# Mamba stage of a four-stage kernel: B by DMA, u in PSUM, the D term as a matmul, z later, preparation in single blocks

## The chip, the cores and the metric

The kernel runs on one core of a Trainium2 chip. The metric is the device time of one execution in microseconds. The numbers of the profile come from one execution of the kernel under the hardware profiler. TensorE is PE in its rows, VectorE is DVE, ScalarE is ACT, GpSimd is POOL, SyncE is SP.

## What is computed

Four stages run on x of 1 x 4096 x 256, each wrapped as `x = x + layernorm(stage(layernorm(x)))`: a Mamba block with a small feed-forward, a ternary feed-forward, an attention over 16 heads, and a mixture of experts. The change touches the Mamba block alone. Cut to what matters:

```python
xz = einsum('bld,ed->ble', x, in_proj_w);  xs, z = split(xz, 2)     # 512 channels each
xs = silu(causal_conv(xs, conv_w, 4 taps) + conv_b)
dt_r, B, C = x_proj(xs)                                             # 16, 16, 16 columns
dt = softplus(dt_r @ dt_proj_w.T + dt_proj_b);  A = -exp(A_log)
h = exp(dt * A) * h + dt * B * xs          # for each of 512 channels x 16 states, over 4096 times
y = sum_over_states(h * C) + D * xs
out = out_proj(y * silu(z))
```

## The kernel before

Time is cut into 8 chunks of 512 columns, the 512 channels into 4 blocks of 128 partitions. A chunk has 32 steps (`STEPS`): step k handles state k % 16 for two channel blocks, 0 and 1 in steps 0 to 15, 2 and 3 in steps 16 to 31. All engines walk through the same loop, `mamba_chunks`: for each step they run `state` (the recurrence), then `post` (the finish of a half, and of the chunk before, called "late"), then `pre` (the preparation of the next chunk, spread over the steps). Each engine's order is the order in which the code is written; semaphores join them. The first chunk's preparation runs ahead of the loop, on its own.

In one step VectorE forms `dBx = u * B` for two blocks (L402, u = dt * xs, with B spread over all partitions in a PSUM bank) and runs two scans over time (L407, `h = dA * h + dBx`). ScalarE supplies `dA = exp(dt * A)` (L332), GpSimd keeps the last column and multiplies h by C in place (L250), and TensorE adds the product to the sum Y over states, as an identity matmul of h into PSUM (`add_up`, L527). h, dA and C have 4 slots (`NR`), so the scan of step k waits until step k-4 is in Y.

B gets to all partitions by TensorE: VectorE splits the 32 rows of B and C into three bf16 parts (five instructions, L382 to L387, after step 21), and `spread_b` (L513) multiplies them by a matrix of ones, two steps ahead of VectorE, into one of two banks. C goes through DRAM: SP stores it at step 24 and loads it in each step, 256 KB broadcast to 128 partitions (L207).

`gate` closes a half of the chunk (after step 17, and after step 1 of the next): two instructions add D * xs to Y (L416), one multiplies by silu(z) (L422). After step 2 TensorE runs the output projection in one burst (L551) and VectorE adds it to X after step 3 (L434).

The preparation `pre` of the next chunk: statistics at step 1, transposes at 5, input projection of xs two blocks at a time at 7 and 11 (L448), convolution as 4 matmuls a block at 9 and 13 (L457), z at 15 and 17, x_proj at 19, dt at 22 and 24 (L507), softplus at 25 to 28, u at 29 and 3 on GpSimd (L238).

## Time and profile before

| | us |
|---|---|
| median of 3 runs | 5552.42 (5550.19 to 5553.8) |
| the profiled execution | 5550.15, its span 5548.5 |
| Mamba stage in the span: first product of chunk 0, end of the last X add | 83.13, 1235.6 |
| VectorE busy between 83 and 1236 | 1015.7 of 1153 |
| TensorE busy there, granted clock | 896.3, 0.91 of full |
| ScalarE, GpSimd busy there | 526.7, 709.9 |

The engine that is busy for most of a stretch bounds it, unless its idle time is caused by another: then both stand in the sum. A granted clock of 1.00 is TensorE at 2.4 GHz, 0.50 at 1.2 GHz, and values between are means over a window. The stages after 1236 are the same code before and after.

### The profile page before, as it was taken

The numbers are of one execution on the slowest core, as the hardware profiler recorded it, in microseconds if no ns is written. First come the engines' busy times: TensorE is split into PE (matmuls) and PEld (weight loads), VectorE is DVE, ScalarE is ACT, GpSimd is POOL, SyncE is SP. The second block draws the span as 40 slices with busy tenths as digits, with TensorE's granted clock in tenths as the row PEclk, the third lists the DMA queues.
The fourth block names the chain that finished last, engine by engine and source line by source line (L and its number), as shares of the span: only waits on it lengthen the run. The fifth ranks groups of instructions, "written<-read, shape, count | busy, mean of one in ns | idle before, by whom it ended". The sixth has DMA issues, their size and how long they took to land. (4 is left out here: it accounts for less than half of the span.)

```text
span 5548.5 us, 86198 instructions
## 1 busy us (share of the span) xinstructions
PE 4558.4 (82%) x21250; PEld 2166.3 (39%) x21250; DVE 4717.8 (85%) x8427; ACT 3513.6 (63%) x8386; POOL 1328.3 (24%) x1850
## 2 busy tenths in 40 slices
PE   6777788859678899899898998989989981389995
PEld 2333333326564233333333333333333320278885
DVE  4888888986555999999999999999999987677777
ACT  4444444522343899999999999989999980123331
POOL 3666666653101011111111111111111113110000
PEclk8899998999889899999999999999999995589998
DMA  2112212120003001011110110101101001000000
GB/s 83 57 59 56 59 57 59 59 74 27 10 0 103 11 13 15 4 14 15 13 15 4 14 15 13 14 4 14 15 13 15 3 3 34 0 20 11 11 9 31
DMA packets 151048, 145.39 MB, mean 26 GB/s; under 512 B 77283, under 2 KB 113638, under 8 KB 147062
## 3 DMA queue, kind: packets, MB, share of 16 engines
q1 hardware_dynamic: 149894, 140.41, 10.9%
q8 instruction: 168, 2.75, 0.2%
q14 instruction: 266, 2.18, 0.1%
q10 hardware_dynamic: 720, 0.05, 0.0%
HBM read 119.18 MB, written 21.23 MB: 25 GB/s over the span
## 5 line engine op out<-in xcount | busy, mean ns | idle before, releaser
L1457 DVE TENSOR_REDUCE a_neg_c<-a_S 128x1 f32<-128x512 f32 x4096 | 2492.9, 682 | 50.2 <-PE a_S L1507 43.4
L1431 ACT ACTIVATE a_S<-a_S,a_neg_c 128x512 f32<-128x512 f32 (+3 forms) x2304 | 1516.6, 662 | 104.9 <-DVE a_neg_c L1457 100.8
L1507 PE MATMUL a_S<-a_k,a_q 96*128 96x512 bf16 x4096 | 1291.4, 395 | 228.2 <-ACT a_S L1431 160.0
L1441 ACT ACTIVATE a_prob<-a_B 128x512 f32<-128x512 f32 (+3 forms) x2304 | 1311.1, 597 | 142.5 <-PE a_B L1521 141.0
L1521 PE MATMUL a_B<-a_q,a_k 99*128 99x512 bf16 (+3 forms) x2304 | 796.6, 368 | 63.2 <-ACT a_prob L1441 42.1
L1507 PEld LDWEIGHTS a_S<-a_k,a_q 96*128 96x128 bf16 x4096 | 345.4, 99 | 1121.0 <-ACT a_S L1431 878.2
L407 DVE TENSOR_TENSOR_SCAN m_h<-m_dA,m_h_end,m_dBx 128x512 f32<-128x512 f32 x512 | 626.5, 1266 | 29.8 <-ACT m_dA L332 25.9
L1393 POOL TENSOR_TENSOR a_prob<-a_prob,a_keep 128x128 f32<-128x128 f32 x512 | 227.3, 454 | 1714.3 <-ACT a_prob L1441 1710.0
L250 POOL TENSOR_TENSOR m_h<-m_h,m_crep 128x1024 f32<-128x1024 f32 x256 | 602.3, 2353 | 37.8 <-POOL m_h_end L246 1.9
L1431 ACT ACTIVATION_READ_ACCUMULATOR a_S<-a_S,a_neg_c 128x1 f32 x2304 | 557.7, 242 | 0.0
L527 PE MATMUL m_Y<-m_h,ident 128*128 128x512 f32 x1024 | 536.4, 652 | 4.3 <-POOL m_h L250 4.3
L1533 PE MATMUL a_zacc<-a_prob,a_vh 128*32 128x512 f32 x3584 | 494.5, 625 | 2.1 <-ACT a_prob L1441 0.3
L1521 PEld LDWEIGHTS a_B<-a_q,a_k 99*128 99x128 bf16 x2304 | 224.3, 99 | 560.9 <-issue 406.5
L332 ACT ACTIVATE m_dA<-m_dt,m_a_neg 128x512 f32<-128x512 f32 x512 | 330.2, 712 | 156.8 <-DVE m_h L407 151.6
L402 DVE TENSOR_TENSOR m_dBx<-m_u,m_B 128x512 f32<-128x512 f32 x512 | 325.7, 683 | 27.7 <-PE m_B L513 23.3
L513 PE MATMUL m_B<-m_bc,spread 96*128 96x512 bf16 x256 | 104.9, 415 | 260.8 <-DVE m_dBx L402 260.4
L527 PEld LDWEIGHTS m_Y<-m_h,ident 128*128 128x128 f32 x1024 | 213.8, 210 | 198.0 <-issue 175.5
L1923 ACT ACTIVATE e_gate<-e_G 128x512 f32<-128x512 f32 x144 | 86.0, 597 | 323.2 <-PE e_U L1964 323.2
L1949 DVE SCALAR_TENSOR_TENSOR Y<-e_O,combine,Y 128x256 f32<-128x256 f32 x576 | 238.2, 477 | 0.2 <-PE e_O L1975 0.2
L1942 DVE TENSOR_TENSOR e_inter_low<-e_inter,e_inter_high 128x512 fp32r<-128x512 f32 x144 | 103.3, 717 | 107.1 <-ACT e_inter_high L1926 107.1
L513 PEld LDWEIGHTS m_B<-m_bc,spread 96*128 96x128 bf16 x256 | 25.0, 98 | 405.6 <-DVE m_dBx L402 252.0
L1938 DVE TENSOR_TENSOR e_inter<-e_gate,e_U 128x512 f32<-128x512 f32 x144 | 99.2, 689 | 77.2 <-ACT e_gate L1923 73.7
(302 smaller groups left out, 6237.8 us busy)
## 6 DMA issues: line engine op xcount, KB each, us to landing
m_crep<-c_states SPq DMA_DIRECT2D x256, 256.0 KB, 3.1
parts<-p_parts SPq DMA_DIRECT2D x48, 256.0 KB, 2.5
a_q<-parts SPq DMA_DIRECT2D x96, 128.0 KB, 6.4
a_k<-parts SPq DMA_DIRECT2D x96, 128.0 KB, 7.1
X<-in_L_attn_x SPq DMA_DIRECT2D x4, 1024.0 KB, 14.0
tail_x<-in_x_tiles SPq DMA_DIRECT2D x8, 512.0 KB, 3.9
z<-a_z SPq DMA_DIRECT2D x16, 256.0 KB, 4.5
o_z<-z SPq DMA_DIRECT2D x8, 512.0 KB, 3.9
```

Of the source, the lines that this page charges most:

```text
L250: nc.gpsimd.tensor_tensor(h[:, slot], h[:, slot], crep[:, slot:slot + 1, :].broadcast_to([P, HALF, CH]), ALU.mult).then_inc(g_ready, 1)
L332: nc.scalar.activation(dA[:, k % NR, j, :], dt[:, b, m, :], ACT.Exp, scale=a_neg[:, m, ds_of(k):ds_of(k) + 1]).then_inc(dA_ready, 1)
L402: nc.vector.tensor_tensor(dBx[:, j, :], u[:, m, :], B[k % 2][:], ALU.mult).then_inc(b_used, 1)
L407: nc.vector.tensor_tensor_scan(h[:, slot, j, :], dA[:, slot, j, :], dBx[:, j, :], h_end[:, ds_of(k), m:m + 1], ALU.mult, ALU.add).then_inc ...
L527: last = nc.tensor.matmul(Y[:, j, :], ident[:], h[:, k % NR, j, :], start=(ds_of(k) == 0), stop=(ds_of(k) == DS - 1))
L1431: nc.scalar.activation(ps, ps, ACT.Exp, bias=neg_c[:, b, i, c:c + 1], accum_out=sums_c[:, b, i, c:c + 1]).then_inc(low_summed, 1)
L1441: nc.scalar.activation(prob[:, x % RING, 0:w], ring_bank("block", x)[:, 0:w], ACT.Exp).then_inc(prob_ready, 1)
L1457: nc.vector.tensor_reduce(neg_c[:, b, i, c:c + 1], S[S_BANK[x]][:], AX.X, ALU.max, negate=True).then_inc(unit_max, 1)
L1507: nc.tensor.matmul(S[S_BANK[x]][:], q[0:QK_ROWS, b, i * P:(i + 1) * P], k[0:QK_ROWS, b, c * KC:(c + 1) * KC], start=True, stop=True).then_ ...
L1521: nc.tensor.matmul(ring_bank(kind, x)[:, 0:w], k[:, b, kb * P:(kb + 1) * P], q[:, b, g * CH:g * CH + w], start=True, stop=True).then_inc(b ...
L1533: last = nc.tensor.matmul(zacc[col:col + VW, :], vh[:, b, kb, :], prob[:, j % RING, :], start=(kb < TPC * (g + 2)), stop=False)
L1949: last = nc.vector.scalar_tensor_tensor(Y[:, tok(c, t), :], O[b][:, t, :], combine[:, tok(c, t), bass.ds(e, 1)], Y[:, tok(c, t), :], ALU.m ...
```

## The change

- B is no longer split and spread by TensorE. ScalarE copies B, C and dt_r in one instruction, SP stores B and C together and loads B per step as it loads C (`brep`, 4 slots), one step ahead of the state (`LEAD`).
- u is copied into two PSUM banks `U` by an identity matmul at steps 15 and 31 (`copy_u`); VectorE's product reads U and brep.
- D * xs is a matmul with a diagonal matrix `skips` that opens the sum Y; `gate` is one multiplication per block, after steps 2 and 18.
- The z projection leaves the preparation: TensorE does it at steps 1 and 2 of its own chunk, ScalarE copies it at 3 and 4 and takes silu at 16.
- Projection and convolution go block by block (steps 9 to 16), the output projection in two halves at steps 3 and 4, and X is added after step 6.

```diff
 # SP
+                def spread_b(k, i, b):
+                    wait_past(sp, b_used, (i * STEPS + k - NR + 1) * HALF)
+                    sp.dma_start(brep[:, k % NR], bc_dram[b, ds_of(k)].partition_broadcast(P)
+                                 ).then_inc(brep_ready[k % NR], 16)
                 def state(k, i, b):
+                    if k + LEAD < STEPS:
+                        spread_b(k + LEAD, i, b)
                     wait_past(sp, g_ready, i * STEPS + k - NR + 1)
...
 # VectorE
-                        own.done(nc.vector.tensor_copy(bc3[:, b], W[0][0:SPLIT * BC, :]))
...
-                        nc.vector.tensor_tensor(dBx[:, j, :], u[:, m, :], B[k % 2][:], ALU.mult).then_inc(b_used, 1)
+                        if ds_of(k) == 0:
+                            dve.wait_ge(u_copied, (i * HALF + k // DS) * HALF + j + 1)
+                        nc.vector.tensor_tensor(dBx[:, j, :], U[:, j, :], brep[:, slot, :], ALU.mult).then_inc(b_used, 1)
...
-                        last = nc.vector.scalar_tensor_tensor(Y[:, j, :], xs[:, b, m, :], skip_d[:, m:m + 1],
-                                                              Y[:, j, :], ALU.mult, ALU.add)
...
-                    nc.vector.tensor_tensor(xs[:, b, cols], Y[:], zs[:, b, cols], ALU.mult).then_inc(y_gated, 1)
+                        nc.vector.tensor_tensor(xs[:, b, m], Y[:, j], zs[:, b, m], ALU.mult).then_inc(y_gated, 1)
...
-                    if k == 1 and late is not None:
+                    if k == 2 and late is not None:
                         gate(late, late_b, 1)
-                    elif k == 17 and i is not None:
+                    elif k == DS + 2 and i is not None:
                         gate(i, b, 0)
...
 # TensorE
+                def copy_u(part, i):
+                    pe.wait_ge(u_ready, i * HALF + part + 1)
+                    for j in range(HALF):
+                        wait_past(pe, b_used, (i * STEPS + part * DS - 1) * HALF + j + 1)
+                        nc.tensor.matmul(U[:, j, :], ident[:], u[:, HALF * part + j, :], start=True, stop=True
+                                         ).then_inc(u_copied, 1)
+                def add_up(k, i, b):
+                    if ds_of(k) == 0:
+                        for j, m in enumerate(ms_of(k)):
+                            wait_past(pe, y_gated, (i * HALF + k // DS - 1) * HALF + j + 1)
+                            nc.tensor.matmul(Y[:, j, :], skips[:, m, :], xs[:, b, m, :], start=True, stop=False)
...
                 def post(k, i, b, late, late_b):
+                    if k in (1, 2) and i is not None:
+                        for m in (0, 1) if k == 1 else (2, 3):
...
+                            into_work(m, 1, zp_ready)
+                    elif k in (3, 4) and late is not None:
+                        q = k - 3
+                        pe.wait_ge(y_gated, (late + 1) * ND)
```

TensorE at the head of a chunk in the loop, before. L513 spreads B for a later step, L527 adds a step to Y, L551 is the output projection; L73 and L523 are waits and registers.

```order
L73 ISA
L513 MATMUL m_B1<-m_bc3,spread 128x512
L523 REGISTER_ALU
L527 MATMUL m_Y<-m_h,ident 128x512 x2
L73 ISA
L513 MATMUL m_B0<-m_bc3,spread 128x512
L73 REGISTER_ALU
L527 MATMUL m_Y<-m_h,ident 128x512 x2
L547 REGISTER_ALU
L551 MATMUL m_W0<-w_out,m_xs 128x256 x8
L551 MATMUL m_W1<-w_out,m_xs 128x256 x8
```

The same place after the change. L499 adds a step to Y, L436 is the z projection, L496 the D term.

```order
L499 MATMUL m_Y<-m_h,ident 128x512 x2
L523 ISA
L436 MATMUL m_W0<-m_xnT,w_in 128x512 x2
L436 MATMUL m_W1<-m_xnT,w_in 128x512 x2
L73 ISA
L496 MATMUL m_Y<-m_xs,m_skips 128x512
L73 REGISTER_ALU
L496 MATMUL m_Y<-m_xs,m_skips 128x512
L497 ISA
L499 MATMUL m_Y<-m_h,ident 128x512 x2
L525 ISA
L436 MATMUL m_W0<-m_xnT,w_in 128x512 x2
```

The spreads are gone, the z projection stands on both sides of the D term, and the D term's first matmul waits for the gate of the half before; the output projection follows further down, with sums between its halves.

VectorE around the gate of the second half, before: L416 and L422 are the gate, L402 a product.

```order
L413 ISA
L416 SCALAR_TENSOR_TENSOR m_Y<-m_xs,skip_d,m_Y 128x512 x2
L419 ISA
L422 TENSOR_TENSOR m_xs<-m_Y,m_zs 128x1024
L73 REGISTER_ALU
```

And after: L410 is the gate, L395 the product, L400 a scan.

```order
L400 SCALAR_TENSOR_TENSOR m_h<-m_dA,m_h_end,m_dBx 128x512
L406 ISA
L410 TENSOR_TENSOR m_xs<-m_Y,m_zs 128x512 x2
L73 ISA
L395 TENSOR_TENSOR m_dBx<-m_U,m_brep 128x512 x2
```

Three instructions became two, and they stand one step later.

## Rows read from the trace of the kernel before

**Rows 1.** Busy time by engine, clock and DMA in the Mamba loop (windows).

```profile
core 0: us, PE busy (x) PEld busy (x) DVE busy (x) ACT busy (x) POOL busy (x), PEclk, DMA share, GB/s
83.00:1236.00 1153.00, 896.25 (x2150) 394.79 (x2150) 1015.70 (x1193) 526.71 (x749) 709.93 (x556) 0.91 0.20 58
```

**Rows 2.** Costliest groups of the page: GpSimd's product with C.

```profile
L250 POOL TENSOR_TENSOR m_h<-m_h,m_crep 128x1024 f32<-128x1024 f32 x256 | 602.3, 2353 | 37.8 <-POOL m_h_end L246 1.9
```

**Rows 3.** Timeline of VectorE; columns: start, duration, engine, line, instruction, idle before.

```profile
482.57 1.27 DVE L402 TENSOR_TENSOR m_dBx<-m_u,m_B 128x512 f32<-128x512 f32 x2
...
486.11 1.27 DVE L402 TENSOR_TENSOR m_dBx<-m_u,m_B 128x512 f32<-128x512 f32 x2
...
495.39 2.27 DVE L392 SCALAR_TENSOR_TENSOR m_dt<-m_dt,m_soft 128x2048 f32<-128x2048 f32 x1
...
518.17 1.42 DVE L416 SCALAR_TENSOR_TENSOR m_Y<-m_xs,skip_d,m_Y 128x512 f32<-128x512 f32 x2 [1.76 <-PE m_Y L527]
...
520.76 1.40 DVE L359 BATCH_NORM_STATS2 m_stats<-X 128x6 f32 x4
...
522.50 1.27 DVE L402 TENSOR_TENSOR m_dBx<-m_u,m_B 128x512 f32<-128x512 f32 x2
...
535.47 1.29 DVE L434 TENSOR_TENSOR X<-m_xn,m_W 128x512 f32 x2 [5.82 <-PE m_W L551]
...
611.27 0.66 DVE L382 CAST m_bc<-m_W 96x512 bf16<-96x512 f32 x1
...
614.83 1.29 DVE L402 TENSOR_TENSOR m_dBx<-m_u,m_B 128x512 f32<-128x512 f32 x2
```

**Rows 4.** What VectorE waited for from 60 to 1260: total, times, longest.

```profile
DVE X L434 <- PE m_W L551: 48.6, 8, 8.7
...
DVE m_Y L416 <- PE m_Y L527: 31.3, 11, 4.8
DVE m_h L407 <- ACT m_dA L332: 25.9, 26, 4.0
DVE m_dBx L402 <- PE m_B L513: 23.3, 14, 3.3
```

**Rows 5.** Timeline of TensorE, head and middle of chunk 3.

```profile
523.82 0.61 PE L513 MATMUL m_B<-m_bc,spread 96*128 96x512 bf16 x1 [5.68 <-DVE m_dBx L402]
...
527.63 7.68 PE L551 MATMUL m_W<-w_out,m_xs 128*128 128x256 f32 x32
...
543.50 1.04 PE L468 MATMUL m_W<-ident,m_xn 128*128 128x128 f32 x8
...
554.23 1.88 PE L527 MATMUL m_Y<-m_h,ident 128*128 128x512 f32 x4
555.95 0.38 PE L513 MATMUL m_B<-m_bc,spread 96*128 96x512 bf16 x1
...
557.88 7.03 PE L457 MATMUL m_W<-m_raw,m_taps 128*128 128x512 f32 x16
```

**Rows 6.** Windows at that head and near the end of chunk 7.

```profile
524.00:528.00 4.00, 4.00 (x6) 1.87 (x6) 4.00 (x5) 0.00 (x0) 2.09 (x5) 0.50 0.00 0
528.00:532.00 4.00, 4.00 (x18) 3.43 (x17) 1.65 (x2) 0.00 (x0) 3.86 (x4) 0.89 0.24 66
...
1190.00:1220.00 30.00, 18.26 (x42) 6.84 (x42) 28.18 (x32) 6.59 (x10) 21.88 (x18) 1.00 0.17 53
```

**Rows 7.** Timeline of the first preparation and the loop's first product.

```profile
41.59 7.03 PE L448 MATMUL m_W<-m_xnT,w_in 128*128 128x512 f32 x16
...
63.76 5.48 PE L507 MATMUL m_W<-m_dtr,w_dt 16*128 16x512 f32 x6 [2.57 <-DVE m_bc L387]
...
83.13 1.29 DVE L402 TENSOR_TENSOR m_dBx<-m_u,m_B 128x512 f32<-128x512 f32 x2 [2.46 <-POOL m_u L238]
```

**Rows 8.** Timeline of VectorE at the end of the stage.

```profile
1223.01 1.41 DVE L416 SCALAR_TENSOR_TENSOR m_Y<-m_xs,skip_d,m_Y 128x512 f32<-128x512 f32 x2 [4.83 <-PE m_Y L527]
...
1234.33 1.28 DVE L434 TENSOR_TENSOR X<-m_xn,m_W 128x512 f32<-128x512 f32 x2 [8.66 <-PE m_W L551]
```

**Rows 9.** DMA issues from 83 to 1230: count, KB each, median us to landing.

```profile
m_crep<-c_states SPq DMA_DIRECT2D x252, 256.0 KB, 3.1
```

More of the change, by code:

```diff
@@ L27 @@
 BC = 2 * DS
-XP = SPLIT * BC + DTR
+XP = BC + DTR
 LN_EPS = 1e-5
@@ L235, in product @@
                     pool.wait_ge(xs_ready, c + 1)
-                    wait_past(pool, b_used, ((c - 1) * STEPS + (part + 1) * DS) * HALF if not isinstance(c, int) or c else 0)
+                    wait_past(pool, u_copied, ((c - 1) * HALF + part + 1) * HALF if not isinstance(c, int) or c else 0)
                     cols = slice(HALF * part, HALF * (part + 1))
@@ L326, in pre, with post @@
                         own.close(S_PRE)
+                def post(k, i, b, late, late_b):
+                    if i is None:
+                        return
+                    if k in (3, 4):
+                        for m in (0, 1) if k == 3 else (2, 3):
+                            act.wait_ge(zp_ready, i * ND + m + 1)
+                            nc.scalar.copy(zs[:, b, m, :], W[m % 2][:]).then_inc(z_copied, 1)
+                    elif k == 16:
+                        act.wait_ge(z_copied, i * ND + ND)
+                        nc.scalar.activation(zs[:, b], zs[:, b], ACT.Silu).then_inc(z_ready, 1)
                 def decay(k, i, b):
@@ L443, in _, with into_work @@
                 pe.wait_ge(w_first, 16 * 2)
-                def into_work(c, m, half):
+                def into_work(m, half, ready):
                     for q in range(KD):
@@ L510, in spread_b @@
-                def spread_b(k, c, b):
-                    pe.wait_ge(bc_ready, c + 1)
-                    wait_past(pe, b_used, (c * STEPS + k - 1) * HALF)
-                    nc.tensor.matmul(B[k % 2][:], spread[:, ds_of(k), :], bc3[:, b], start=True, stop=True
-                                     ).then_inc(b_spread, 1)
-                def spread_first(c, b):
-                    pe.wait_ge(spread_ready, 1)
-                    for k in range(2):
-                        spread_b(k, c, b)
@@ L521, in add_up @@
-                def add_up(k, i):
+                                pe.wait_ge(x_dbl_ready, c + 1)
+                            elif m >= 2:
+                                pe.wait_ge(v_ready, c * ND + m - 1)
+                            nc.tensor.matmul(W[(m + 1) % 2][:], w_dt[BC:XP, m * P:(m + 1) * P],
+                                             x_dbl[BC:XP, b], start=True, stop=True).then_inc(dtp_ready, 1)
+                def copy_u(part, i):
+                    pe.wait_ge(u_ready, i * HALF + part + 1)
+                    for j in range(HALF):
+                        wait_past(pe, b_used, (i * STEPS + part * DS - 1) * HALF + j + 1)
+                        nc.tensor.matmul(U[:, j, :], ident[:], u[:, HALF * part + j, :], start=True, stop=True
+                                         ).then_inc(u_copied, 1)
@@ L535, in state @@
+                    if k == DS - 1:
+                        copy_u(1, i)
+                    elif k == STEPS - 1 and (not isinstance(i, int) or i + 1 < NCH):
+                        copy_u(0, i + 1)
                     if k >= 2:
-                        add_up(k - 2, i)
+                        add_up(k - 2, i, b)
                     elif not isinstance(i, int) or i > 0:
-                        add_up(STEPS + k - 2, i - 1)
+                        add_up(STEPS + k - 2, i - 1, 1 - b)
                 def post(k, i, b, late, late_b):
@@ L2024, in host_arrays @@
     c = np.ascontiguousarray
-    spread = np.zeros((SPLIT * BC, BC, P), np.float32)
-    for r in range(BC):
-        for s in range(SPLIT):
-            spread[s * BC + r, r, :] = 1
     xp = g["L0_attn_x_proj_w"].T
@@ L2071, in host_arrays @@
         "ident": np.eye(P, dtype=np.float32),
-        "spread": c(spread[:, :DS]).reshape(SPLIT * BC, DS * P),
     }
```

211 lines of the change are left out of this document (82 added, 129 removed).

## The prediction, made before the changed kernel was run

> **What bounds the kernel now.** I read the windows first. From 83 to 1236 us the Mamba loop has VectorE busy for 1015.7 of 1153 us, TensorE for 896.3, GpSimd for 709.9, ScalarE for 526.7 [rows 1]. So VectorE bounds the loop, and TensorE is near enough to decide what VectorE's other 137 us are. The waits of VectorE say it: it waits for the output projection (48.6 us), for the sum Y before a gate (31.3), for dA (25.9) and for a spread B (23.3) [rows 4]. The first, second and fourth are TensorE's, and dA is late where ScalarE had stood behind TensorE's preparation. The timeline then gives the prices.
>
> A steady step of VectorE starts every 3.54 us (482.57 to 486.11). Beside the steps a chunk costs it: a gate 2.59 us (518.17 to 520.76), statistics 1.74 (520.76 to 522.50), the bf16 split of B 3.56 (611.27 to 614.83), dt 2.27 with some 0.1 of overlap, so 2.2, and the two X additions 1.29 with 0.1 of overlap, so 1.2 [rows 3]. Check against the trace: from the first product at 83.13 [rows 7] to the end of the last scan, 1223.01 less its 4.83 of waiting, 1218.2 [rows 8], is 1135.1 us. In it stand 256 steps (906.2), 15 gates (38.9), 7 statistics (12.2), 7 splits (24.9), 7 dt (15.4), 7 X additions (8.4): 1006.0. The listed waits of this stretch are 129.1 less the last two, 4.83 and 8.66: 115.6 [rows 4, 8]. Left are 13.5 us of small restarts and unlisted waits. The account closes within 1.2%.
>
> **What leaves VectorE.** The split, 7 x 3.56 = 24.9 us. Of each gate, two additions of D * xs: what stays is two multiplications with one PSUM input on 128x512, the same form and size as the X addition pair, 1.29, so 1.3 per gate and 15 x 1.3 = 19.5 less [rows 3]. The product reads U in PSUM and brep in SBUF where it read u in SBUF and B in PSUM: one input from each memory as before. The trace has no product with these sides exchanged. I take the present 0.64 (half of the 1.27 pair); the gate's first instruction, which also mixes the memories, takes 1.42 the pair, 0.07 more each [rows 3], and I keep 0 to +0.07 over 512 products, 0 to 36 us, for the range. No row suggests a gain. VectorE's own work becomes 906.2 + 15 x 1.3 (19.5) + 12.2 + 15.4 + 8.4 = 961.7 us.
>
> **What TensorE gains and loses.** Its price for one fp32 matmul of 512 columns is 0.86 us: a sum of two takes 554.23 to 555.95, 1.72, and the eight of two convolutions 7.03 with the tail [rows 5]. Per chunk 32 spreads go (0.22 each, the 1.93 between 555.95 and 557.88 less a sum of 1.71 [rows 5], so 7 us), four copies of u and four D terms come (8 x 0.86 = 6.9 us). Its work does not shrink. What changes is what waits for it: no product of VectorE does any more, only the scan (step k-4 must be in Y), the gates, the X addition and, through ScalarE, dA.
>
> The stretch to look at runs from one gate (after step 2) to the next (after step 18). TensorE cannot start Y again before the first half of the first gate, and the second gate needs step 15 in Y. In between it has in its queue: D terms 1.7, sums of steps 0 to 15 (16 x 1.72 = 27.5), two z blocks 3.4, the output projection (7.68 with part of it at half clock [rows 5], so 6.9 at full), transposes 1.0, four projections 6.9, four convolutions 13.8, copy of u 1.7: 63.0 us. VectorE in the same stretch has 0.65 + 16 x 3.54 + 1.2 = 58.5 us. So TensorE is late by 4.5 us even at full clock. Queued one behind the other, it shows as a wait of the scans of steps 5 and 6 and of the X addition, and the rest at the gate after step 18.
>
> Clock: TensorE idles before this stretch. Its last sum of the chunk before is done some 4.6 us after VectorE's step 31 (GpSimd's 2.35 [rows 2] and 0.3 around it, then 1.72), two z blocks take it to 8.0, and the gate's first half comes at 3.54 + 3.54 + 1.74 + 3.54 + 0.65 = 13.0: 5 us idle. Before, after 5.68 us idle at 523.82 [rows 5], the clock was 0.50 until 528 and 0.89 in the next 4 us [rows 6], so low for about 5.1 us from the start, which costs half of that, 2.6 us. I take this. The wait per chunk is then 7.1 us, in chunks 1 to 6: 42.6.
>
> The trace has a thin stretch that bears on the quiet steps 23 to 31, where only sums are left: from 1190 to 1220 TensorE is busy for 18.3 of 30 us, at clock 1.00 [rows 6]. So I expect it to come to the head at full clock.
>
> A rule speaks against the change here: by the Trainium skill, "TensorE: Matmul & The Clock Gate" (What's actually happening), the low clock is the default and activity lifts it, so that matmuls taken out of a thin stretch would leave it low. By that rule TensorE would come to the head slow and rival B would hold, about 5450 instead of 5422.
>
> Chunk 0 has no gate or output projection at its head. From the product of step 7 on, TensorE has nine sums, four projections, four convolutions and the copy, 15.5 + 6.9 + 13.8 + 1.7 = 37.9 us, against VectorE's twelve steps less the 6.4 after which step 7 is multiplied by C: 36.1. Wait 1.8. Chunk 7 has only the head: 17.3 us of D terms, three sums, z and output projection, and 2.6 for the clock, against 0.65 + 4 x 3.54 = 14.8: about 5. I take 4.5, since its idle is shorter. Waits in all 42.6 + 1.8 + 4.5 = 48.9. Of the 13.5 small restarts, most of which stood with waits, I keep 4.
>
> Other moved steps cost nothing, by these covers. The copy of u at step 31 needs VectorE's products of that step, and two scans, 2.4 us, hide the 0.9 of each block; if TensorE were still behind by more than 1 us, the next product would wait. ScalarE takes two more table loads a chunk, beside 527 of 1153 us busy [rows 1]. GpSimd's u waits for the copy instead of the products; it comes 4 and 12 steps before its copy. SP's queue: the load of B for step k+1 stands ahead of the load of C for step k and waits for the products of step k-3, so it is issued three steps early and lands in 3.1 us as C does [rows 9], 9.4 us before use. DMA share goes from 0.20 [rows 1] to 0.4. The store stands at step 24 as before, its wait is now ahead of B's first load at step 31, some 25 us later.
>
> **Ahead of the loop and behind it.** The z projection, 7.03 us of TensorE before x_proj, goes (6.9). The wait for the split (2.57) and one of two copies (0.5) go [rows 7]. Two copies of u come before the first product: one block at half clock 1.7 and a handover of 0.3. Net 8.0 us: the first product at 75.1. At the end the gate loses 1.3 and the first X addition (0.6) goes under the second half of the projection: 17.4 us from the last scan to 1235.6 become 15.4 [rows 8].
>
> **The sum.** 75.1 + 961.7 + 48.9 + 4 + 15.4 = 1105.1 against 1235.6: 130.5 us less. On the profiled execution, 5550.15 (span 5548.5), that is 5419.6; it lies 2.3 below the median 5552.42, so the median becomes about 5422.
>
> **Rivals.**
> A. TensorE doesn't hold VectorE up: its queue drains at the pace of the steps. For it: VectorE may be held a little at each of several places and TensorE's work overlaps. Against: 63.0 over 58.5 is an account of rows. 5422 - 49 = 5373.
> B. TensorE is later than counted: the clock stays low for another 6 us of the head, or ScalarE, held at a copy, holds up dA. For: ScalarE's 25.9 us [rows 4]. Against: preparation in single blocks cuts the longest burst between two sums from 6.9 us to 3.4. 3 to 5 us more in seven chunks: about 5450.
> C. The product with exchanged memories takes 0.07 us more, as the gate's instruction does: 5422 + 36 = 5458.
> D. Slower than before: the loads of B arrive late. Twice 256 KB a step on one queue; if transfers queued so that each landed over 12.5 us after issue (3.1 + 9.4), every step would wait, and at 0.51 us a step beyond, 13.0 us, 256 steps would give back the 130 us. At 14 us the time is 5422 + 256 x 1.5 = 5806. Against: 3.1 us now at a DMA share of 0.20.
>
> **How the numbers follow.** Forecast 0.63, A 0.09, B 0.16, C 0.08, D 0.03, and 0.01 for a gain that is lost elsewhere. The range from 5388 to 5458 takes in the forecast with a clock that is not low (2.6 x 7 = 18 less) and a little of A, and all of B and C. A measurement of this kernel tells about 0.2% (11 us) from no change. Faster 0.96, same 0.01, slower 0.03.
>
> **What would show it.** In the changed profile: steady steps of 3.54 us; a product of 0.68 us (C: 0.75); gates of 1.3; first product near 75, last X addition near 1105. The waits of VectorE should be for TensorE alone: scans 5 and 6, the X addition, the gate after step 18, some 49 us in all, no wait for brep, U or dA. Clock 0.5 for about 5 us behind each head gate. TensorE without a gap from the head gate to the gate after step 18. I am wrong if VectorE waits for a DMA, if those waits are under 25 or over 80 us, or if steady steps change.

## The result and the profile after

The changed kernel takes 5426.53 us (median of 4 runs, 5417.64 to 5433.41). The kernel before, run beside it, takes 5551.31. The ratio is 0.9774 with a 95% interval from 0.9757 to 0.9791, so 2.3% faster. The prediction on record was 5422 with a range from 5388 to 5458. Run again (a0, below) the kernel takes 5420.81 and the ratio is 0.9793, with an interval [0.9772, 0.9813] that reaches just past 2% faster.

The profiled execution took 5433.41 us (span 5431.7). First its window over the loop, which answers to [rows 1]; behind the length stand busy time and instructions of TensorE, its weight loads, VectorE, ScalarE and GpSimd, then the granted clock, the DMA share and GB/s.

```profile
75.00:1110.00 1035.00, 869.62 (x2031) 376.94 (x2029) 965.12 (x1140) 547.09 (x756) 711.04 (x557) 0.95 0.42 130
```

VectorE is busy for 965.1 us, where the account gave it 961.7 in the loop; what is left beside it is 70 us where it was 137. TensorE's busy time fell by only 27 us. From the page, the groups for the scan, GpSimd's product with C and VectorE's product with B (busy and mean ns, then idle time before), and the loads of B:

```profile
L400 DVE TENSOR_TENSOR_SCAN m_h<-m_dA,m_h_end,m_dBx 128x512 f32<-128x512 f32 x512 | 625.6, 1264 | 31.9 <-PE m_Y L499 18.6
...
L253 POOL TENSOR_TENSOR m_h<-m_h,m_crep 128x1024 f32<-128x1024 f32 x256 | 603.1, 2356 | 37.8 <-POOL m_h_end L249 1.9
...
L395 DVE TENSOR_TENSOR m_dBx<-m_U,m_brep 128x512 f32<-128x512 f32 x512 | 327.2, 684 | 10.4 <-PE m_U L488 6.5
...
m_brep<-bc_states SPq DMA_DIRECT2D x256, 256.0 KB, 3.2
```

The product with exchanged memories has a mean of 684 ns; a pair of them takes 1.27 us, as before [rows 3]. So rival C (0.07 more) is out. The load of B lands in 3.2 us at twice the DMA share, and no wait of VectorE names it: rival D is out. GpSimd's product kept its 2.35 us [rows 2].

What VectorE waited for from 60 to 1140 us (total, times, longest), which answers to [rows 4]:

```profile
DVE m_h L400 <- PE m_Y L499: 18.6, 15, 1.7
DVE m_xs L410 <- PE m_Y L499: 18.0, 8, 4.8
DVE m_h L400 <- ACT m_dA L340: 12.4, 12, 1.5
DVE X L422 <- PE m_W L535: 9.3, 9, 3.8
...
DVE m_dBx L395 <- PE m_U L488: 6.5, 9, 4.7
...
DVE m_dBx L395 <- issue: 3.8, 2, 2.0
...
DVE m_h L400 <- DVE m_dBx L395: 0.8, 4, 0.2
```

The waits for the output projection fell from 48.6 us to 9.3, of which 6.6 stand at the stage's end. The gates' wait for Y fell from 31.3 to 18.0, the wait for dA from 25.9 to 12.4, and none for a spread B is left. New is that the scan waits for Y, 18.6 us where it was 2.3.

The timeline of VectorE shows the first product (predicted at 75.1), the head of chunk 4 with its waits of 1.5 us behind a gate, the gate after step 18 in chunks 0 and 4, and the end of the stage, which answers to [rows 8] (start, duration, engine, line, instruction, idle before):

```profile
71.17 0.70 DVE L395 TENSOR_TENSOR m_dBx<-m_U,m_brep 128x512 f32<-128x512 f32 x1 [4.66 <-PE m_U L488]
...
143.22 1.29 DVE L410 TENSOR_TENSOR m_xs<-m_Y,m_zs 128x512 f32<-128x512 f32 x2 [1.83 <-PE m_Y L499]
...
593.78 1.27 DVE L410 TENSOR_TENSOR m_xs<-m_Y,m_zs 128x512 f32<-128x512 f32 x2
...
605.17 2.45 DVE L400 TENSOR_TENSOR_SCAN m_h<-m_dA,m_h_end,m_dBx 128x512 f32<-128x512 f32 x2 [1.51 <-ACT m_dA L340]
...
610.34 2.45 DVE L400 TENSOR_TENSOR_SCAN m_h<-m_dA,m_h_end,m_dBx 128x512 f32<-128x512 f32 x2 [1.53 <-PE m_Y L499]
...
659.43 1.29 DVE L410 TENSOR_TENSOR m_xs<-m_Y,m_zs 128x512 f32<-128x512 f32 x2 [1.89 <-PE m_Y L499]
...
1095.39 1.29 DVE L410 TENSOR_TENSOR m_xs<-m_Y,m_zs 128x512 f32<-128x512 f32 x2 [4.83 <-PE m_Y L499]
...
1103.94 0.69 DVE L422 TENSOR_TENSOR X<-m_xn,m_W 128x512 f32<-128x512 f32 x1 [2.77 <-PE m_W L535]
```

The stage ends at 1104.63 (1103.94 + 0.69), 131.0 us earlier than before (1235.6). From the first product to the end of the last scan (1095.39 - 4.83 = 1090.56) it takes 1019.4 us. TensorE at the sum of step 7 in chunk 0, and then in that head of chunk 4, which answers to [rows 5]:

```profile
104.92 1.98 PE L499 MATMUL m_Y<-m_h,ident 128*128 128x512 f32 x4 [1.55 <-POOL m_h L253]
...
594.50 3.61 PE L496 MATMUL m_Y<-m_xs,m_skips 128*128 128x512 f32 x4 [4.72 <-DVE m_xs L410]
...
657.51 1.88 PE L499 MATMUL m_Y<-m_h,ident 128*128 128x512 f32 x4
660.17 1.98 PE L496 MATMUL m_Y<-m_xs,m_skips 128*128 128x512 f32 x4 [0.78 <-DVE m_xs L410]
```

In chunk 4 it stands idle for 4.72 us before the head, takes 3.4 us (594.50 to 597.94) for D terms of 1.7 (half clock), and from there has no gap until the sums of step 15 are done at 659.2. In chunk 0 it still waits for GpSimd at 104.92 and has no gap from there until the sums of step 15 are done at 143.0. The windows of the head of chunk 4, to be held against [rows 6], show the granted clock third from the end; 1.00 is 2.4 GHz, 0.50 is 1.2:

```profile
576.00:580.00 4.00, 2.25 (x6) 0.74 (x5) 4.00 (x5) 1.33 (x2) 3.28 (x3) 1.00 0.70 183
...
592.00:596.00 4.00, 1.50 (x2) 0.84 (x3) 4.00 (x6) 0.00 (x0) 2.94 (x5) 0.80 0.48 131
596.00:600.00 4.00, 4.00 (x8) 1.62 (x7) 3.79 (x5) 0.00 (x0) 3.86 (x4) 0.78 0.38 131
600.00:604.00 4.00, 4.00 (x11) 1.76 (x10) 3.64 (x4) 1.29 (x3) 2.90 (x3) 1.00 0.41 124
```

After the stage nothing was changed. Yet from its end to the end of the span it takes 4327 us here, 4313 in the profile of before, 4311 in a0, 4320 in e1. This part varies by 16 us from execution to execution with no edit, so a difference of the whole time of 10 us says little. For the experiments I compare the loop, which repeats to 0.7 us in a0, and the stage's end, which repeats to 1.7, and name the whole time beside them.

### The profile page after: what moved, and what is told of

Its sections match the earlier page's. It is cut to its first block and busy times, and to the rows that moved or that the text cites. A ratio compares the mean times of both kernels' runs of the same rounds, so it can differ in the third digit from the quotient of the medians.

```text
span 5431.7 us, 85998 instructions
## 1 busy us (share of the span) xinstructions
PE 4541.3 (84%) x21122; PEld 2150.0 (40%) x21122; DVE 4667.5 (86%) x8374; ACT 3537.0 (65%) x8394; POOL 1330.9 (25%) x1850
## 5 line engine op out<-in xcount | busy, mean ns | idle before, releaser
L400 DVE TENSOR_TENSOR_SCAN m_h<-m_dA,m_h_end,m_dBx 128x512 f32<-128x512 f32 x512 | 625.6, 1264 | 31.9 <-PE m_Y L499 18.6
L253 POOL TENSOR_TENSOR m_h<-m_h,m_crep 128x1024 f32<-128x1024 f32 x256 | 603.1, 2356 | 37.8 <-POOL m_h_end L249 1.9
L499 PE MATMUL m_Y<-m_h,ident 128*128 128x512 f32 x1024 | 504.6, 627 | 101.2 <-POOL m_h L253 101.1
L499 PEld LDWEIGHTS m_Y<-m_h,ident 128*128 128x128 f32 x1024 | 193.6, 198 | 386.7 <-issue 197.5
L395 DVE TENSOR_TENSOR m_dBx<-m_U,m_brep 128x512 f32<-128x512 f32 x512 | 327.2, 684 | 10.4 <-PE m_U L488 6.5
L1700 PE MATMUL r_bank<-ident,r_n 128*128 128x128 f32 x64 | 15.7, 427 | 181.1 <-DVE r_n L604 181.1
L1959 PE MATMUL e_O<-e_w_high,e_inter_high 128*128 128x256 f32 x576 | 161.9, 281 | 1.4 <-DVE e_inter_low L1926 1.4
```

What stands on the lines that cost most here:

```text
L253: nc.gpsimd.tensor_tensor(h[:, slot], h[:, slot], crep[:, slot:slot + 1, :].broadcast_to([P, HALF, CH]), ALU.mult).then_inc(g_ready, 1)
L395: nc.vector.tensor_tensor(dBx[:, j, :], U[:, j, :], brep[:, slot, :], ALU.mult).then_inc(b_used, 1)
L400: nc.vector.tensor_tensor_scan(h[:, slot, j, :], dA[:, slot, j, :], dBx[:, j, :], h_end[:, ds_of(k), m:m + 1], ALU.mult, ALU.add).then_inc ...
L499: last = nc.tensor.matmul(Y[:, j, :], ident[:], h[:, k % NR, j, :], start=False, stop=(ds_of(k) == DS - 1))
```

## The experiments

| Run | first product | loop | stage ends | whole time |
|---|---|---|---|---|
| changed kernel | 71.2 | 1019.4 | 1104.6 | 5426.5 |
| a0, the same again | 68.7 | 1020.1 | 1102.9 | 5420.8 |
| e1, z projection at steps 0 and 1 | 72.7 | 988.4 | 1075.2 | 5400.8 |
| e2, TensorE's idle time filled | 68.7 | 1007.5 | 1090.4 | 5409.2 |
| e3, one tap of four | 62.6 | 1022.5 | 1099.1 | 5425.1 |
| e4, u read from SBUF | 68.8 | 1045.4 | 1128.3 | 5448.1 |
| e5, e1 and last convolution later | 70.6 | 985.4 | 1070.1 | 5388.2 |
| e6, B part undone | 73.8 | 1055.7 | 1143.6 | 5462.6 |
| e7, D part undone | 70.7 | 1037.7 | 1126.9 | 5443.6 |
| e8, e5 and rest of the preparation later | 72.5 | 974.2 | 1060.8 | 5381.2 |
| e9, order undone | 78.0 | 1033.9 | 1126.0 | 5444.6 |

"Loop" is from the start of the first product to the end of the last scan, read from each timeline as above. The first product varies by 2.5 us between two executions of one kernel (71.2, 68.7). e2, e3, e4, e6, e7 and e9 are one execution each, so their whole times have no interval; the loop of every run is read from one profile. The theory under test is the one of the prediction: VectorE bounds, and what is lost beside its own work is lost because TensorE has 63 us of work where VectorE has 58.5, plus the low clock. The rival is that each wait has a local cause, a burst in somebody's queue.

### a0: the changed kernel again

> The changed kernel once more, on the chip of the kernels beside it. Every theory: stage end (last X addition) within 3 us of 1104.6. The first execution was 14 us longer than before in the stages that the change leaves alone, 10 of them in the attention. If that belongs to the change, it comes back: (kernel time less stage end) some 4326 against 4313 before. If it is variation between executions, it lies anywhere between.

It repeats: 5420.81 us (5416.04 to 5435.49), the same waits in the same places, the loop 0.7 us longer. Behind the stage's end it takes 4311 us, as little as the kernel before, so the 14 us more of the first profile there do not belong to the change.

### e1: the z projection before the first gate

```diff
-                    if k in (3, 4):
-                        for m in (0, 1) if k == 3 else (2, 3):
+                    if k in (1, 2):
+                        for m in (0, 1) if k == 1 else (2, 3):
...
-                    if k in (1, 2) and i is not None:
-                        for m in (0, 1) if k == 1 else (2, 3):
+                    if k in (0, 1) and i is not None:
+                        for m in (0, 1) if k == 0 else (2, 3):
```

> The changed kernel with its z projection two steps earlier: TensorE does z blocks 0 and 1 at step 0 and 2 and 3 at step 1 (it was 1 and 2), ScalarE copies them at 1 and 2 (it was 3 and 4). Theory T (TensorE's queue between the gate after step 2 and the gate after step 18 sets the length of a chunk): 3.4 us of TensorE leave that stretch, its idle time before the head falls from 5 to about 2 us so that the clock stays up. The waits of VectorE in chunks 1 to 7 fall from some 6 to 1 or 2 us each; the stage, from 0 to the last X addition, ends near 1073 instead of 1104.6, the kernel takes about 5395 us. Rival S (ScalarE, held at its z copies behind TensorE, delays dA): the 1.5 us waits for dA at the head go, 6 x 1.5 = 9 us, the rest stays: stage end near 1096. Rival N (the waits are granularity of the loop and stay): 1104, nothing gained.

The loop takes 988.4 us, 31.0 less, and the stage ends at 1075.2, where 1073 was expected. The whole kernel: 5400.8, ratio to before 0.9743 [0.9718, 0.9768]. VectorE's waits, and TensorE at the sum of step 7 in chunk 4:

```profile
DVE m_xs L410 <- PE m_Y L499: 18.0, 8, 4.8
...
DVE m_h L400 <- ACT m_dA L340: 3.9, 8, 0.6
DVE m_h L400 <- PE m_Y L499: 1.4, 2, 1.0
...
604.20 1.99 PE L499 MATMUL m_Y<-m_h,ident 128*128 128x512 f32 x4 [0.49 <-POOL m_h L253]
```

The head's waits are gone (18.6 to 1.4, 12.4 to 3.9), and the clock is 1.00 in every window from 584 to 608. But the 18.0 before the gates stands unchanged to the tenth. By the prediction's account the stretch should have kept about 1 us of wait: with two z blocks less and no slow start TensorE has 63.0 - 3.4 = 59.6 us in place of 65.6, against VectorE's 58.5. And TensorE no longer comes through the stretch in one piece: it runs dry at 604.20, where it waits 0.49 us for GpSimd's product. Nothing of the head is left in its queue then, yet the gate waits as before. What it does from there until the sums of step 15 are done (642.29) takes 38.1 us. The gate's 1.89 is a loss of its own, made between step 7 and step 15.

### e2: TensorE kept busy before the head

The second of the z blocks is computed three times over, at a place where TensorE stands idle; nothing else changes.

```diff
+                            if m == 1:
+                                for q in (0, 1, 0, 1):
+                                    nc.tensor.matmul(W[1][:], w_in[:, q, (ND + 1) * P:(ND + 2) * P],
+                                                     xnT[:, q, :], start=(q == 0), stop=(q == KD - 1))
```

> The changed kernel with z block 1 computed three times over instead of once (same values in the same bank), at step 1, so that TensorE's 5 us idle ahead of the head gate is filled. It adds 3.4 us of work per chunk and nothing to the stretch behind the gate. Theory (5.1 us at half clock behind the head gate cost 2.6 us a chunk): clock near 1.00 in the head windows, waits of chunks 1 to 7 down by about 2.5 us each, stage end near 1104.6 - 17 = 1087. Rival (the low clock is covered by VectorE's own slack, or comes back from elsewhere): stage end 1102 to 1106. Rival (the added work itself holds the D term up): later than 1106.

Work that computes nothing new makes the stage end 14.3 us earlier, 11.9 of it in the loop and 2.4 ahead of it, where the first product varies by as much anyway; the expectation was an end at 1087, and it ends at 1090.4. The granted clock over the loop rises from 0.95 to 0.98, the scan's waits for Y fall from 18.6 to 12.3 and for dA from 12.4 to 7.2. This is the price of the slow start by itself: 11.9 over seven heads is 1.7 us each, where the prediction had 2.6. The changed kernel's timeline says the same: D terms of 1.7 us took 3.4, and the sum behind them 1.7.

### e3: a convolution of one tap

It leaves out three of the four taps, so TensorE has some 10 us less to do in the middle of each stretch.

```diff
-                    for q in range(DC):
+                    for q in range(1):
```

> The changed kernel with one convolution tap instead of four: three of four convolution matmuls are left out, which is part of the computation. It takes 12 x 0.86 = 10.3 us of TensorE out of every chunk, 10.3 out of 63 in the stretch from gate to gate, all behind step 10. Theory T: the wait at the gate after step 18 (1.9 us in each of seven chunks) and the 0.55 us waits for dA behind it go, the 3 waits of 1.5 us at the head stay, since the convolutions stand behind them: stage end near 1104.6 - 7 x 2.5 - 5 for the first preparation = 1082. Rival (that gate waits for GpSimd's product or a fixed latency, not for TensorE's queue): the waits of 1.9 us stay, stage end near 1100.

The expectation missed. The end was expected at 1082; it came at 1099.1, and all the gain stands ahead of the loop. The loop itself grew by 3.1 us. VectorE's waits:

```profile
DVE m_h L400 <- PE m_Y L499: 29.1, 24, 1.8
DVE m_h L400 <- ACT m_dA L340: 20.1, 12, 1.8
...
DVE m_xs L410 <- PE m_Y L499: 4.8, 1, 4.8
```

The gates inside the loop wait no more: 13.2 us gone. But the scans behind the gates wait 18.2 us more. The windows of a head show what TensorE did ahead of it:

```profile
580.00:584.00 4.00, 2.07 (x5) 0.57 (x3) 3.96 (x13) 2.40 (x4) 2.93 (x5) 1.00 0.39 110
584.00:588.00 4.00, 1.20 (x2) 0.69 (x3) 4.00 (x6) 0.00 (x0) 2.94 (x5) 0.63 0.37 131
588.00:592.00 4.00, 4.00 (x7) 1.52 (x6) 4.00 (x5) 0.00 (x0) 3.86 (x4) 0.52 0.37 131
```

TensorE is busy for 3.3 us of 8 there, and the clock is 0.63, then 0.52 while it is busy throughout. The same now happens at the gate after step 18, where the changed kernel had no slow stretch. TensorE's timeline at that gate (VectorE's gate is at 650.33):

```profile
651.04 3.78 PE L496 MATMUL m_Y<-m_xs,m_skips 128*128 128x512 f32 x4 [5.29 <-DVE m_xs L410]
654.62 2.93 PE L499 MATMUL m_Y<-m_h,ident 128*128 128x512 f32 x4
```

It has run out of work, stands for 5.29 us until VectorE's gate frees Y, and then takes 6.4 us (651.04 to 657.48) for D terms and two sums that take 3.6 at full clock (660.17 to 663.80 in the changed kernel). The scan two steps on waits 1.42 for Y, the next but one 1.84 for dA. So the convolution's work became idle time, and the half clock behind it cost what the work had. Over the loop the clock is 0.91 where it was 0.95. It also shows that the account of 63.0 against 58.5 isn't what sets the waits: with 10.3 less (12 matmuls of 0.86) it would leave none.

### e4: u read from SBUF as before, B from SBUF as now

```diff
-                        nc.vector.tensor_tensor(dBx[:, j, :], U[:, j, :], brep[:, slot, :], ALU.mult).then_inc(b_used, 1)
+                        nc.vector.tensor_tensor(dBx[:, j, :], u[:, ms_of(k)[j], :], brep[:, slot, :], ALU.mult).then_inc(b_used, 1)
...
-                    if k == DS - 1:
-                        copy_u(1, i)
```

> The changed kernel without the copy of u: VectorE's product reads u and brep, both in SBUF; TensorE loses its four copies a chunk. Theory P (where the operands lie does not matter, as the 0.68 us of the product say, which did not change when the sides were exchanged): product 0.68 us, step 3.54, stage end 1095 to 1104, about 3.4 us less of TensorE per chunk. Rival L, by the Trainium skill, SBUF - State Buffer, on the port pair that VectorE and GpSimd share: an instruction of VectorE with two SBUF inputs and one of GpSimd that reads SBUF exclude each other. GpSimd's 2.36 us and the two products 1.18 would stand one behind the other in every step; with the scans between them a step would take 4 us and more instead of 3.54, at 0.5 to 1.2 us a step 130 to 300 us: stage end 1230 to 1400, slower than the kernel before the change at its upper end.

Neither expectation held: the stage ends at 1128.3, between the 1095 to 1104 of a copy that was for nothing and the 1230 or more of a product that stands behind GpSimd each time. The groups of VectorE's product and of GpSimd's two instructions:

```profile
L253 POOL TENSOR_TENSOR m_h<-m_h,m_crep 128x1024 f32<-128x1024 f32 x256 | 661.3, 2583 | 37.8 <-POOL m_h_end L249 1.9
...
L395 DVE TENSOR_TENSOR m_dBx<-m_u,m_brep 128x512 f32<-128x512 f32 x512 | 390.9, 807 | 6.6 <-issue 4.1 <-POOL m_u L241 2.5
...
L249 POOL TENSOR_TENSOR m_h_end<-m_h,m_zero 128x2 f32<-128x2 f32 x256 | 142.0, 555 | 148.3 <-DVE m_h L400 148.2
```

VectorE's product costs 807 ns in the mean and up to 2842 singly, where it cost 684; GpSimd's product 2583 for 2356 and its small copy 555 for 246. So the two engines hold each other up once both of VectorE's inputs are in SBUF. In the steady steps it is GpSimd that is longer (its product 2.62 us, its small copy 0.55), and a step of VectorE takes 3.55 us, as before; VectorE pays in the steps where something has shifted the two. Its products cost 63.7 us more (390.9 for 327.2). Its waits in the loop fell by some 37 (16.0 listed for 53.3), since TensorE has more time and no copy of u, which leaves the 26.0 that the loop grew. The Trainium skill, "SBUF — State Buffer" (Who interferes with whom), has the rule: a VectorE instruction with two SBUF inputs contends with a GpSimd instruction that reads SBUF, and the one that starts later stands. The runs agree in kind. At GpSimd's whole instruction for every step, the expectation by that rule, it would have been over 130 us.

### e5: the last convolution one step later

On top of e1, TensorE's fourth convolution moves from step 16 to 17.

```diff
-                    elif k in (11, 12, 15, 16):
-                        convolve(c, {11: 0, 12: 1, 15: 2, 16: 3}[k])
+                    elif k in (11, 12, 15, 17):
+                        convolve(c, {11: 0, 12: 1, 15: 2, 17: 3}[k])
```

> z two steps earlier as in e1, and the convolution of block 3 one step later (17 instead of 16), so that the sum of step 15, for which the gate after step 18 waits, stands ahead of it in TensorE's queue. Theory T (the 1.9 us at that gate, the same in every chunk, are TensorE's preparation queue): they go, 7 x 1.9 = 13 us; xs comes 1.7 us later, which may cost some of it in waits for dA behind the gate: stage end 1062 to 1068 instead of 1075.2, kernel 8 to 12 us less than e1. Rival (the gate's wait is latency of GpSimd's product and the sum): the wait stays, stage end 1074 to 1076. Rival (the delay moves to dA in full): 1075.

The stage ends at 1070.1, a little behind the expected 1062 to 1068; whole time 5388.2, ratio 0.973 [0.9713, 0.9747]. No gate after step 18 waits any more. So its 1.89 us had a local cause: the wait goes with the 3.4 us of convolution (654.08 to 657.51 in the changed kernel) that stood ahead of the last sums. The loop gets only 3.0 us shorter (the other 2.1 stand ahead of it), which is nearer to the rival that moves the delay to dA in full. VectorE's waits, and ScalarE at the copy of that convolution:

```profile
DVE m_h L400 <- ACT m_dA L340: 13.1, 7, 2.1
...
DVE m_xs L410 <- PE m_Y L499: 4.8, 1, 4.8
...
639.69 0.69 ACT L301 ACTIVATE m_xs<-m_W,conv_b 128x512 f32<-128x512 f32 x1 [4.96 <-PE m_W L445]
```

ScalarE has come to the copy at its old step and stands there for 4.96 us; the dA that is queued behind comes 2.1 us late at most, seven times (13.1 us, where e1 had 3.9).

### e6: B spread by TensorE again

The split, the bf16 parts, the 0/1 matmuls and the two PSUM banks for B come back, u stays in SBUF; the D term and the order are the changed kernel's, but for the dt projection, which goes back to steps 22 and 24.

```diff
-                        nc.vector.tensor_tensor(dBx[:, j, :], U[:, j, :], brep[:, slot, :], ALU.mult).then_inc(b_used, 1)
+                        nc.vector.tensor_tensor(dBx[:, j, :], u[:, m, :], B[k % 2][:], ALU.mult).then_inc(b_used, 1)
...
+                    if k + 2 < STEPS:
+                        spread_b(k + 2, i, b)
```

> The changed kernel with the first part undone: B split in three bf16 parts by VectorE and spread by TensorE two steps ahead, the product reads u in SBUF and B in PSUM, no copy of u; gates, z and block order stay as changed. By the account: 7 x 3.56 = 24.9 us of split come back, the start is 3 us later, and VectorE again waits for a spread behind each convolution, 10 to 25 us: stage end 1104.6 + 38 to 53 = 1143 to 1158. If the gain was from the other parts (gate, z, blocks) the end stays under 1120.

The loop grows by 36.3 us and the stage ends at 1143.6, at the lower edge of what was expected. VectorE's busy time in the loop grows by 31.4 us (997.0 for 965.5). Of it 24.9 is the split, and 5.5 are the dt steps (2.96 us in the mean where it was 2.27). Its idle time grows by only 4.9: the waits for the spread and at the gates come back, while those of the scan for Y and dA fall from 31.0 to 12.8. The two that come back:

```profile
DVE m_xs L425 <- PE m_Y L519: 24.3, 8, 4.8
...
DVE m_dBx L410 <- PE m_B L503: 13.8, 15, 1.2
```

### e7: the D term on VectorE again

```diff
+                    for j in range(HALF):
+                        m = HALF * part + j
+                        last = nc.vector.scalar_tensor_tensor(Y[:, j, :], xs[:, b, m, :], skip_d[:, m:m + 1],
+                                                              Y[:, j, :], ALU.mult, ALU.add)
...
-                            nc.tensor.matmul(Y[:, j, :], skips[:, m, :], xs[:, b, m, :], start=True, stop=False)
```

> The changed kernel with the D term back on VectorE: two additions ahead of the two multiplications of each gate, no D matmuls. VectorE gets 15 x 1.4 = 21 us more in the loop and 1.4 behind it. Theory T: in the stretch behind the gate after step 2 TensorE has 1.7 us less to do but starts 1.4 us later, so that stretch gets no shorter and no longer beyond the gate itself; in all 10 to 22 us later, stage end 1115 to 1127. Rival (TensorE's relief pays for it): 1104 to 1108.

The stage ends at 1126.9, within the 1115 to 1127 expected. The loop grows by 18.3 us: VectorE's busy time in it by 19.9 (985.4 for 965.5), while its idle time falls by 1.6. The end behind the last scan grows by 4.5 (18.5 for 14.1): the last gate is longer, and the first X addition falls behind. So the 3.4 us that the D terms take on TensorE in each chunk cost the changed kernel at most some 1.6 us in all eight chunks together.

### e8: the rest of the preparation a step later too

On top of e5; the copy of the last convolution and what follows it move one step, of which these two lines matter most.

```diff
-                    elif k in (14, 15, 18, 19):
-                        m = {14: 0, 15: 1, 18: 2, 19: 3}[k]
+                    elif k in (14, 15, 18, 20):
+                        m = {14: 0, 15: 1, 18: 2, 20: 3}[k]
...
-                    elif k == 18:
+                    elif k == 19:
```

> The kernel of the run before (z projection early, last convolution two steps later), with the rest of the preparation moved one step later too: ScalarE copies the last convolution at step 20, x_proj stands at step 19 on TensorE and its copy at step 22, the dt projection at steps 22 and 23, exp and ln and dt one step later each, the copy of u at GpSimd from step 28. In the run before, dA came 2.1 us late behind the gate after step 18, in seven chunks (13.1 us in all), and the sum Y 1.5 to 1.9 us late a few steps on. Theory: dA is late because ScalarE stands in its queue at the copy of a convolution that TensorE has not finished. With the copy a step later the wait for dA goes: 7 x about 2 = 14 us less, loop 971 to 975, the last X addition near 1057 to 1060, the kernel near 5376. Rival: VectorE and TensorE have no slack in this stretch, so the lateness only moves on, to a scan that waits for Y or to dt at step 28; then the waits sum to as much, loop 982 to 988 and the last X addition 1067 to 1073. Third: the shorter way from dt to the first product of the next chunk makes the new wait, for U or u, 1 to 3 us a chunk at its start.

Loop 974.2 us and end 1060.8, as the first theory expected; neither the wait for dA nor one for dt at step 28 is left:

```profile
DVE m_dBx L395 <- PE m_U L488: 8.7, 14, 4.7
...
DVE m_h L400 <- ACT m_dA L340: 0.6, 2, 0.3
```

With 961.7 us of VectorE's own work in 974.2, the loop has 12.5 us of loss. This is the fastest version tried: 5381.15 us (5369.4 to 5388.18), ratio to the kernel before 0.9685 [0.9666, 0.9704], 0.9 points below the changed kernel.

### e9: the order undone

The sources of B, u and D are the changed kernel's; the step numbers, the pairs of blocks, z ahead of x_proj and the output projection in one piece are those of before.

```diff
-                    elif k in (11, 12, 15, 16):
-                        convolve(c, {11: 0, 12: 1, 15: 2, 16: 3}[k])
+                    elif k in (9, 13):
+                        for m in (0, 1) if k == 9 else (2, 3):
+                            convolve(c, m)
```

> Only the order is undone: the changed kernel's sources (B by DMA, u through PSUM, D as a diagonal product) with the old step numbers, the preparation in pairs of blocks, z ahead of x_proj, the output projection in one piece at step 2. VectorE's own work is as in the changed kernel, 961.7 by the account of the prediction. Theory of the prediction: TensorE's work is what VectorE waits for, so here the waits of the kernel before stay, out projection about 40, gates 26, dA 25, less what the spreads freed: loop 1045 to 1085, the first product near 76, and the last X addition 1140 to 1180, 35 to 75 later than in the changed kernel. Rival: without a product that needs the spread B, VectorE is no longer held at short distance, TensorE has the whole chunk to catch up, and the order is worth little: the last X addition under 1130, waits under 65 us in all.

The theory's numbers missed: the loop is 1033.9 us, not 1045 to 1085, and the stage ends at 1126.0, under the 1130 of the rival, whose waits of under 65 us missed too (69.5 us idle in the loop). The order is worth 14.5 us in the loop and 6.9 ahead of it. The waits, then VectorE at step 16 of chunk 2, and TensorE ahead of that step:

```profile
DVE m_dBx L390 <- PE m_U L496: 39.0, 27, 4.7
DVE m_xs L405 <- PE m_Y L507: 18.7, 8, 4.8
DVE X L417 <- PE m_W L535: 15.8, 9, 3.8
DVE m_h L395 <- ACT m_dA L335: 11.7, 7, 2.0
...
401.83 0.70 DVE L390 TENSOR_TENSOR m_dBx<-m_U,m_brep 128x512 f32<-128x512 f32 x1 [3.16 <-PE m_U L496]
...
392.19 7.03 PE L440 MATMUL m_W<-m_raw,m_taps 128*128 128x512 f32 x16
```

The largest wait is one that neither expectation named. 34 of the 39.0 us for U stand in the loop: at step 16 of seven chunks the product waits some 3.3 us for the copy of u, which TensorE has queued behind two convolutions in one piece (392.19) and a sum. In the changed kernel, where projections of single blocks stand ahead of that copy, the wait is 0.16.

The output projection still stands in one piece of 7.07 us, and VectorE waits for it 0.84 us in most chunks where it was 6. TensorE's timeline at such a head, to be held against [rows 5]:

```profile
475.86 1.98 PE L504 MATMUL m_Y<-m_xs,m_skips 128*128 128x512 f32 x4 [2.85 <-DVE m_xs L405]
...
479.39 7.07 PE L535 MATMUL m_W<-w_out,m_xs 128*128 128x256 f32 x32
```

It starts with the gate's first half (VectorE's gate at 475.14), at full clock. Before, a spread of B stood ahead of the sums in TensorE's queue, and it waited for VectorE's next product, which came behind the gate and the statistics: the gate was done by 520.8 [rows 3], but TensorE went on at 523.82 after 5.68 us idle, at half clock [rows 5, 6]. This wait of TensorE for VectorE went with the spread, and at this head the low clock with it; elsewhere in the loop it is still there (over the loop the clock is 0.96, and the sum at 457.99 takes 3.63 us after 3.51 us idle).

## Why the prediction was right, and where it missed

**The sum.** Predicted 1105.1 for the end of the stage, measured 1104.6; predicted median 5422, measured 5426.5. That the end comes within half a microsecond is luck: 3.9 us too late at the start and 1.3 behind the last scan stand against 4.8 too few in the loop:

| Term | predicted | measured |
|---|---|---|
| first product | 75.1 | 71.2 |
| VectorE's own work in the loop | 961.7 | 965.5 busy between the first product and the end of the last scan |
| listed waits in the loop | 48.9 | 53.3 |
| small rest | 4 | 0.6 beside that busy time |
| behind the last scan | 15.4 | 14.1 |

The 53.3 are 18.6, 13.2 (the gates but the last), 12.4, 2.7 (X but the last two), 1.8 (U after the first), 3.8 and 0.8.

**Ahead of the loop.** The step "net 8.0 us" was mis-sized: it was 12.0 (83.13 to 71.17). The copy of u and its handover cost 2.2 where 2.0 was said. The rest came earlier than counted: x_proj by 9.0 and not 6.9 (43.53 for 52.51), from x_proj to dt 1.6 and not 0.5, and from the first dt matmul to the end of the last copy of dt 3.7 and not 2.57 (6.2 us for 9.9). I had costed only what was removed. Of the rest, x_proj itself took 5.33 us for 6.30; what brought the others is not shown, and the first product varies by 2.5 us between two executions anyway. In the old order, with the three new sources, it stands at 78.0 (e9).

**VectorE's own work.** Right: steps of 3.54, a product of 684 ns, gates of 1.27. e7 confirms the gates (19.9 us of busy time for 19.5), e6 the split (24.9 inside the 31.4 by which its busy time grows).

**The waits.** The size was right: from 594.50 to 659.2 TensorE took 64.7 us without a gap, where 63.0 and 2.6 were counted, and 53.3 us of waits stand for 48.9. The reason was partly wrong. The step that sets TensorE's 63.0 us against VectorE's 58.5 treats the stretch as one queue, whose lateness at the gate comes down from the head. It does not. All seven gates after step 18 wait the same, 1.89 us, and 1.83 in chunk 0, which has no gate and no output projection at its head. e1 took the z blocks and the slow start away, TensorE ran dry at step 7, and the gate's wait stayed; e3 took 10.3 us of work, and the waits moved. The account that fits every gate is the one that the prediction made for chunk 0 alone: from the product of step 7 on 37.9 us against 36.1, a wait of 1.8. Measured are 38.1 us, in chunk 0 (104.92 to 143.0) and in e1 (604.20 to 642.29) alike. Moving one convolution of 3.4 us behind the sums of step 15 ends it (e5). The other 4 us or so of a chunk are made in the head itself, by the z blocks and the output projection between sums, at a low clock (e1 removes them). The step that all waits are for TensorE and none for dA failed: 12.4 us are for dA, six times 1.51 at the head and six times 0.55 behind the gate after step 18. ScalarE's timeline at the head shows how they come about:

```profile
601.58 0.59 ACT L331 COPY m_zs<-m_W 128x512 f32<-128x512 f32 x1 [9.95 <-PE m_W L436]
...
603.77 5.21 ACT L340 ACTIVATE m_dA<-m_dt,m_a_neg 128x512 f32<-128x512 f32 x8
```

ScalarE stands at the copy of z that TensorE makes late, and eight dA are queued behind it. Small waits that the prediction did not have are 0.16 us a chunk for U (0.69 in chunk 0), and 1.96 and 1.84 us with no releaser (at 452 and 711, where the written loop of two chunks turns).

**The clock.** The step was right in kind: 4.72 us idle where 5 were predicted, then 0.80 and 0.78 in two windows, and TensorE did come to this place at full clock after the thin steps (1.00 from 576 on, with 2.25 of 4 us busy). It was over-sized: TensorE worked at half clock for 3.4 us and not 5.1 (594.50 to 597.94), which costs 1.7 us and not 2.6, and e2 gives 1.7 too. By the rule that the prediction weighed, the Trainium skill, "TensorE: Matmul & The Clock Gate" (What's actually happening), the low clock is the default and activity lifts it. The trace agrees for the idle stretches, in e3 most of all, but through the thin steps the clock stayed at 1.00, and 5450 was not reached.

**The rivals.** A (no holding up) gave 5373. It was not what happened; e8, with other step numbers, comes near it: 5381 with 12.5 us of loss. B's second half, ScalarE held at a copy, did happen, with 12.4 us of waits for dA, but mostly in place of waits for Y: all waits together are 4.4 us over the forecast, where the rival asked for some 28. C and D fell on the rows of the changed kernel's profile.

**What each part is worth.** Undone by itself, B costs 38.9 us of the stage's end, D 22.3, the order 21.4, and the copy of u 23.7 if B stays in SBUF. The first three make 82.6 of 131.0; each is read from one execution, and the first product alone varies by 2.5. The rest belongs to no part alone. In the old order the three new sources together are worth 101.2 us of the loop (1135.1 of before less 1033.9 of e9); in the new order B and D undone singly cost 36.3 + 18.3 = 54.6. If those two simply add, which no run shows, the old sources cost less in the new order than they did in the old.

**What stays open.** No run has the old order and the spreads with D and u as new, so how the 46.6 us between 101.2 and 54.6 divide was not tried. Nor does a run say what the 1.9 us at the loop's turn are. The 16 us by which the later stages vary come with no edit, and no run here says from what.

## To carry to other kernels

A sum of one engine's work against another's can give the size of a loss and miss its place. Begin it where the queue last ran dry: from step 7 on it gave 1.8 us, and seven gates waited 1.83 to 1.89. Then look for the longest burst between two things that the bound engine needs, and move that burst by a step, then follow the engine that copies its result (the loop gained 3 us by e5 alone and 14 with e8). Before taking work from TensorE, see what stands in its place: idle time ahead of a burst is paid for in clock, and useless work there was worth 12 us here.

## What was not expected of the hardware

- Taking 10 us of matmuls out of each chunk made the loop 3.1 us longer, as the clock fell to 0.52 and 0.63 at the heads (e3); adding matmuls to idle time made it 11.9 shorter (e2).
- VectorE and GpSimd hold each other up when VectorE reads both inputs from SBUF, but in the steady steps of e4 it was GpSimd, which has slack there, that stood: its two instructions grow by 0.5 us a step, VectorE's 512 products by 63.7 us in all (e4).
- Which of two inputs lies in PSUM makes no difference to a 128x512 fp32 product: 684 ns, a pair 1.27 us.
- A second stream of 256 KB broadcasts at a DMA share of 0.42 landed in 3.2 us where one stream took 3.1.
